# A graph network with 70 instead of 68 dense blocks in its second and third aggregation

### What is the reference?

```python
h = relu(layernorm(x))
norm = deg_inv[src] * deg_inv[dst]
m = norm[:, None] * (h[src] + h[src] * h[dst] @ W1.T + b1)
x = x + leaky_relu(segment_sum(m, dst))              # first aggregation
h = relu(layernorm(x))
g = relu(h @ Ws0.T + mean(h[src] over dst) @ Wn0.T + c0)   # second
x = x + g @ Ws1.T + mean(g[src] over dst) @ Wn1.T + c1     # third
```

### What does the change do?

`STEPS` gives the number of dense blocks in each aggregation. The second and the third now have 70 dense blocks and 28 tails; 14 late blocks are built in place of 12. Blocks 68 and 69 move from the tails to the late blocks. Everything else (the spots of the visits, the spread of the tails) follows from this one line.

```diff
-STEPS = (56, 68, 68)
+STEPS = (56, 70, 70)
```

### What does the profiler show before the change?

One profiled execution on the slowest core, in us unless ns is written; L12 is line 12 of the kernel. 1 busy time (PEld: TensorE's weight loads), 2 busy tenths in 40 slices (PEclk: granted clock), 3 DMA queues, 4 the chain that ended last, 5 costly groups with the idle time before them and its releaser, 6 DMA issues.

```text
span 3339.4 us, 73461 instructions
## 1 busy us (share of the span) xinstructions
PE 2971.3 (89%) x27729; PEld 2597.3 (78%) x27729; DVE 1936.5 (58%) x5525; ACT 1320.7 (40%) x3331; POOL 2232.1 (67%) x2220
## 2 busy tenths in 40 slices
PE   1058888899998898989899999999999999999998
PEld 0045577778887787878788888888888888888888
DVE  6689999999998898989344445432222221222221
ACT  1324566678877787878244444421110000000000
POOL 6716866767777777777466655566664777677673
PEclk9998999999999999999999999999999999999999
DMA  7362344445555455545566666675665666666664
GB/s 207 100 126 78 103 119 123 128 151 159 148 161 149 140 150 165 157 139 149 161 202 222 218 203 211 219 240 190 215 205 163 219 220 218 207 209 211 216 215 153
DMA packets 479015, 581.78 MB, mean 174 GB/s; under 512 B 62620, under 2 KB 443265, under 8 KB 478169
## 3 DMA queue, kind: packets, MB, share of 16 engines
q1 hardware_dynamic: 352132, 404.43, 37.6%
q0 software_dynamic: 69168, 145.24, 15.9%
q10 hardware_dynamic: 57360, 27.34, 2.9%
HBM read 412.81 MB, written 164.77 MB: 173 GB/s over the span
## 4 chain that ended last, share of the span: by engine, by line
PE 59%; POOL 17%; DVE 15%; issue 7%; DMA 1%; ACT 1%; ACTq 0%; DVEq 0%; POOLq 0%
PE ps L1666 48%; POOL arena L1443 13%; DVE arena L1971 6%; DVE arena L1966 5%; PE ps L1579 4%; PE ps L1638 4%; POOL arena L1412 3%; PE ps L1614 2%; DMA arena<-parts,arena 1%; DVE arena L1985 1%; PE ps L1604 0%; DVE arena L2038 0%; POOL arena L1420 0%; DVE arena L2072 0%; DVE arena L2078 0%
## 5 line engine op out<-in xcount | busy, mean ns | idle before, releaser
L1443 POOL DMA_INDIRECT arena<-parts,arena x1991 | 2052.6, 1031 | 835.2 <-issue 574.6
L1666 PE MATMUL ps<-arena 128*128 128x256 f16 (+2 forms) x18816 | 2464.1, 273 | 65.9 <-DVEq L2039 59.7
L1666 PEld LDWEIGHTS ps<-arena 128*128 128x128 fp8e3 x18816 | 1802.8, 98 | 284.3 <-ACT arena L1235 61.0
L1235 ACT ACTIVATE arena<-ps 128x392 fp8e3<-128x392 f32 x2176 | 1048.4, 500 | 626.2 <-PE ps L1638 583.6
L1638 PE MATMUL ps<-arena 128*128 128x196 bf16 (+1 forms) x5806 | 784.3, 240 | 76.8 <-DVE arena L1971 66.8
L1638 PEld LDWEIGHTS ps<-arena 128*128 128x128 bf16 x5806 | 498.6, 100 | 189.3 <-DVE arena L1971 78.4
L1971 DVE TENSOR_TENSOR arena<-arena 128x1176 bf16<-128x1176 bf16 (+6 forms) x1016 | 645.0, 635 | 0.0
L1985 DVE TENSOR_TENSOR arena<-arena 128x256 bf16<-128x256 bf16 x864 | 233.1, 314 | 698.2 <-PE ps L1579 688.3
L1966 DVE TENSOR_TENSOR arena<-arena 128x768 bf16<-128x768 bf16 (+5 forms) x1016 | 539.9, 531 | 102.4 <-PE ps L1638 87.0
L1579 PE MATMUL ps<-arena 128*128 128x256 f16 (+1 forms) x1991 | 291.5, 275 | 37.9 <-DMA arena<-parts,arena 37.5
L2054 DVE SCALAR_TENSOR_TENSOR arena<-ps,rdegs,arena 128x128 f32<-128x128 f32 x196 | 68.7, 350 | 382.5 <-PE ps L1666 357.0
(11 more groups left out here) (192 smaller groups left out, 1141.3 us busy)
## 6 DMA issues: line engine op xcount, KB each, us to landing
arena<-counts SPq DMA_DIRECT2D x132, 1568.0 KB
counts<-arena SPq DMA_DIRECT2D x68, 1568.0 KB
arena<-parts,arena POOLq DMA_INDIRECT x1991
arena<-table SPq DMA_DIRECT2D x294, 64.0 KB
arena<-parts SPq DMA_DIRECT2D x28, 448.0 KB, 5.1
parts<-arena ACTq DMA_DIRECT2D x108, 64.0 KB
table<-arena ACTq DMA_DIRECT2D x108, 64.0 KB
parts<-arena SPq DMA_DIRECT2D x14, 455.0 KB, 10.1
```

Of the source, the lines that this page charges most:

```text
L1235: act.activation(to, ps[:, unit_bank(q), 0:(b - a) * tiles].rearrange("p (n a) -> p a n", n=b - a), ACT.Copy, saturate=False).then_inc(s_e ...
L1443: pool.indirect_dma_start(to, None, parts_of[nth], bass.IndirectOffsetOnAxis(ap=tail_idx[:, i, first + c:first + c + 1], axis=0)).then_inc ...
L1666: m = pe.matmul(bank(b, 0, w), stage[k][:, a, :], rows_in[nth][:, a, 0:w], start=e == 0, stop=e == tiles - 1, skip_group_check=True)
```

### What were the times without the change?

| | before |
|---|---|
| median of 3 runs | 3340.87 us (3340.34 to 3341.63) |
| the profiled execution | 3341.46 us, span 3339.4 us |
| TensorE busy | 2971.3 us (89%) |
| VectorE busy | 1936.5 us (58%) |
| ScalarE busy | 1320.7 us (40%) |
| GpSimd busy | 2232.1 us (67%) |
| chain that ended last | PE 59%, POOL 17%, DVE 15%, issue 7%, DMA 1%, ACT 1% |
| costliest group of TensorE | products of dense blocks, L1666, 18,816, busy 2464.1 us |
| costliest group of GpSimd | gathers, L1443, 1,991, busy 2052.6 us, mean 1,031 ns |

### What was predicted before the run?

The prediction took TensorE to bound both later aggregations: 42.8 us of added dense products plus 12 us of build, less 9.2 us of removed tail products, gave +45.6 us, about 3386 us, with a range of 3379 to 3393 us.

### Faster or slower?

Run time went up by 1.4%.

The kernel with 70 dense blocks takes 3388.58 us (median of 6 runs, 3386.44 to 3392.70) against 3341.25 us before on the same chip (3340.29 to 3348.76): ratio 1.0138, 95% interval 1.0125 to 1.0151, slower by 47.3 us. The profiled execution took 3389.63 us, its span 3387.9 us.

What follows compares the result with a forecast made beforehand.

Steps and rivals of the forecast that it cites:

- The limit: Both later aggregations: TensorE, busy for the whole of each 200 us stretch, sets the time; saved gathers are off the path.
- The price of the swap: Second and third aggregations: two more dense blocks each add 42.8 us in all; two fewer tails each remove 9.2 us.
- the 0.109 us: Dense blocks of both later aggregations: each product costs TensorE 0.109 us, 392 products in all.
- The build: Building the two added dense blocks: 128 visits at an estimated 0.095 us, 12 us in all; evictions and comparisons fit beside.
- The rival: Products beside gathers: 84 fewer give back over 0.5 us each, near 3335 us; chances 0.02 faster, 0.03 within 0.2%.

### Why was the prediction right, and the term that it lacked?

The change turns two blocks of destinations from tails into dense blocks in the second and third aggregation. A tail costs TensorE one product for each gather of GpSimd, here 21; a dense block costs 98 products with stored edge counts, which must be built once, by 64 small matmuls (visits) for a block. The kernel was predicted to go from 3340.9 to 3386 us and took 3388.6 (before, in the same runs, 3341.3).

**The limit.** The prediction said that TensorE sets the time of both later aggregations, so that its added work is added time, and the gathers saved on GpSimd bring nothing. This is the main cause of the measured rise, and it held: TensorE got 392 products and 128 visits more and 84 products less, and it is busy for 949.1 of 955.4 us of the second aggregation and 808.4 of 810.0 us of the third, its busy time rose by 28.6 and 16.7 us where the aggregations grew by 28.1 and 16.9 us, and GpSimd's busy time fell by 34 and 39 us without any of it appearing in the span.

**The price of the swap.** Two dense steps of 98 products for two tails of 21 were forecast, by half of 42.8 and half of 9.2 us, at 16.8 us in each aggregation. The third, where nothing else changed, grew by 16.9 us. In the second, 17.0 of the 28.1 us remain when the 11.1 us of the build (below) are taken off. The border itself changed little: the first two dense steps of the second aggregation take 31.3 us in place of 32.4, with 0.3 us of waiting for gathers in place of 2.9, and 1.8 us for a load of counts, which is new.

**What the 0.109 us are.** That they are TensorE's columns, not the load of the 1,568 KB of counts that each dense step needs, is shown by a kernel in which the 14 late blocks have 128 columns in the third aggregation in place of 256: their products start every 0.056 us, and TensorE's busy time falls by 67.6 us. The aggregation fell by 47.9 us only, since TensorE then waited 21.4 us for counts, against 1.7 us in the changed kernel. The Trainium skill (TensorE: Matmul & The Clock Gate, Back-to-back issue gap) gives 262 cycles of the 2.4 GHz clock for a matmul of 256 columns, which is 0.109 us, and the trace agrees with 6.88 us for 63 in a stretch whose granted clock is 1.00. The same section has about 81 ns for a 128-column matmul in a sustained stream with its weight load; here 0.056 us were measured inside a run of 53 such pairs, which is what the 134 cycles of its table give, and the measurement decides.

**The build.** 128 visits were forecast at 0.095 us, 12 us. A visit takes 0.34 / 4 = 0.085 us in the chain of waits, so the visits are 10.9 us, and two transposes beside them 0.2 us: 11.1 us, and the estimate from mixed stretches was 1 us too high. With the counts of both blocks built but both blocks left as tails, the second aggregation grew by 13.0 us and the third by nothing (it was 0.5 us shorter). Of these 13.0 us 1.65 are not the build: behind a wait the granted clock was 0.50 for some 3 us in that execution, and 50 matmuls took 7.16 us in place of 5.51. The kernels before and after the change have 1.00 throughout both aggregations. Without it the build is 11.3 us.

**The rival.** The strongest way to a kernel that is not slower was that saved gathers give back half a microsecond each. With 74 of the 84 put back, each waited for but read by no product, the aggregations were 7.5 us longer in the profiled execution. They hold a wait of 5.2 us for the first gathers of the second aggregation, in place of 0.3, and about 4.2 us of products at a granted clock of 0.50 behind two waits. In whole runs, each group against its own runs of the kernel before, the difference is 4.7 us and not clear of noise. The prediction said that nobody waits for these gathers; at the start of the second aggregation TensorE can wait for them. What they are worth is at most 0.1 us each, a fraction of the 47 us.

**The missing term.** The prediction's sum has no term for the end of the kernel, behind the last dense product. The sum of its terms, 45.6 us, answers to 44.9 us up to there; the other 3.6 us of the profiled executions (12.3 us from the last product to the end, 8.7 before) lie behind all of the arithmetic. VectorE's last four instructions are the same in both and end 3.6 us behind the last product; then comes only the closing of the engines, in which GpSimd's queue drains for 7.4 us in place of 1.5. In the profiled executions this is why the 48.5 us between the spans lie above the sum; the build, 1 us too high in it, hides a part. That the measured 47.3 us fell in the range needed no knowledge of this term: the range of 14 us was wide enough for it.

### What carries over to other kernels?

Where one engine is busy all of a stretch, price a change by that engine's instructions alone and count them: 392 products and 128 visits, less 84 products, gave 45.6 us where the two stages grew by 44.9. Work saved on another engine, here 72 us of GpSimd, is no gain, but look at the borders between stages, where a first transfer can be late. Before a small excess of one execution is given to its edit, look at the granted clock of short windows: a mean of 1.00 over 900 us hid 3 us at 0.50 and 1.65 us of time. Before shortening the limiting engine's step, look at what stands behind it: here halving the columns of 14 of the 70 steps gave 48 of the 68 us by which TensorE's busy time fell, and waits for the loads of counts took the rest.

### What did the runs show of the hardware that was not expected?

The end of the program, behind the last result, differs between programs that compute the same thing. From the last dense product to the end of the span there are 8.7 us before, 9.7 us with the build alone, 10.3 us with the gathers put back, 12.3 us after the change and 12.4 us with half columns. The instruction records of the closing line, of the kernel before (duration in ns min/median/max, then first and last start in us):

```profile
L269 POOLq DRAIN  x1: 1522/1522/1522, 3335.3 to 3335.3; - x1
L269 PEldq DRAIN  x1: 8/8/8, 3338.5 to 3338.5; - x1
```

and of the kernel after:

```profile
L269 POOLq DRAIN  x1: 7406/7406/7406, 3380.2 to 3380.2; - x1
L269 PEldq DRAIN  x1: 73/73/73, 3384.1 to 3384.1; - x1
```

GpSimd's queue drains for 1.5 us before, and other engines are the last to come. After, it drains for 7.4 us, up to 3387.6 us, and the span closes 0.3 us later. The changed kernel and the one with half columns have instruction streams of equal length (74,478 instructions) and the same end, 12.3 and 12.4 us with drains of 7.41 and 7.40 us, which fits an end that belongs to the program rather than to the execution, though each is one execution. In every kernel the drain begins some 4.7 us behind the last dense product; it lasts 4.8 us with the build alone and 5.4 us with the gathers put back. GpSimd's last gather had ended long before: it has no busy time in the last stretch of any window above. What decides the length was not tried, and stays open.

The second surprise is the 0.056 us from one product of 128 columns to the next, beside weight loads whose records are 0.098 us long: a stream of pairs ran faster than its weight loads last one by one.

The third is that a wait of TensorE was sometimes paid twice. Behind waits of 2.3 us (build alone), 5.2 us and 1.7 with 0.3 us (gathers put back), and 2.6 and 2.9 us (half columns), the granted clock was 0.50, the level of 1.2 GHz, for 3 to 7 us, and products of 256 columns started some 0.2 us apart in place of 0.109 (10 of them in 2.01 us in the build alone). Each time this cost 1.65 to 2.5 us. Behind a wait of 2.5 us in the kernel before and of 1.8 us in the changed one the clock stayed at 1.00, so the length of the wait alone does not tell which it will be; what does was not tried.
